# Attention over windows of 3x3 pixels on eight cores: input loads spread over three queues, scores kept in PSUM

## The chip, the cores and the metric

The kernel runs on one Trainium2 chip, on all 8 cores (two dies of four). Each core works on an eighth of the batch, 1024 images of 9x9 pixels and 64 channels in float32, and the cores exchange nothing. The metric is the device time of one execution, in microseconds, of the slowest core. The engines of a core are named as in the profile: PE (TensorE), DVE (VectorE), ACT (ScalarE), POOL (GpSimd) and SP (SyncE, which here only issues DMAs). Each has its own instruction stream and runs it in order; semaphores tie them together.

## What is computed

Cut to what matters. `x` is (8192, 9, 9, 64); the windows are 3x3 with stride 2, so 4x4 of them overlap on an image.

```python
n = group_norm(x, G=32)                            # groups of 2 channels, per image
qkv = einsum('bhwc,oc->bhwo', n, w_qkv)            # 4 heads of 16
q, k, v = heads(windows(qkv))                      # 16 windows, 9 pixels each
attn = softmax(einsum('bhwid,bhwjd->bhwij', q, k) * 16 ** -0.5 + bias)
out = einsum('bhwij,bhwjd->bhwid', attn, v)
canvas = zeros(b, 9, 9, 64)                        # overlapping windows are added up
canvas[:, rows, cols, :] += out
h1 = gelu(layer_norm(einsum('bhwc,oc->bhwo', canvas, w1) + b1) * ln_g + ln_b)
return x + einsum('bhwc,oc->bhwo', h1, w2) + b2
```

## The kernel before

A core goes through its images in 64 steps of 16. The stages of a step lie up to 8 iterations apart: in iteration t the kernel loads x of step t+2, turns and normalises x of step t, projects q, k and v of step t-1, makes scores and softmax of step t-2, turns the attention weights of step t-3 and applies them in t-3 and t-4, sums the overlapping windows of step t-5, works on the hidden layer of step t-6 and stores step t-8. The order on every engine is written out by hand in its `iteration(t)`, so that each engine always has work of several steps in its row. Most stages are cut into two halves, j = 0 and j = 1 (images of one half each), with a buffer and a semaphore of their own; the turns of the weights and `attend` are cut into quarters r = 0 to 3.

The path of a half: PE turns x (`turn_x`, L702) into PSUM; DVE makes the group statistics and subtracts the mean (L569 to L591); POOL takes the power -1/2 (`group_rstd`, L329) and multiplies (`normalise`, L339). PE projects v (L726) and q, k (L712), ACT copies them out (L433, L443, L422). PE makes the scores (`scores`, L744) in the PSUM bank SC, which both halves share. DVE works on them in `shift`: it adds the position bias (L599) and writes the result to an SBUF tile `score`, one for each half; takes the maximum over each row of nine (L602) into `top`; and subtracts it (L609, two instructions) into `prob`. ACT takes the exponential (L449), DVE sums and inverts (L616, L619, in `invert`), POOL multiplies the weights (`weigh`, L355). PE turns them (L761), ACT copies them to `flat` (L456), SP scatters `flat` to `turned` with four DMAs (`place_w`, L259), and PE applies them to v (`attend`, L775). ACT copies the result (L463), SP writes it to DRAM and reads it back in another order (`put_o`, L268, and `get_o`, L275), DVE sums the overlapping windows (L628), PE makes the hidden layer (`hidden`, L798), ACT copies it, POOL squares it (`square_hid`, L365), and so on to the output on PE (L823), the addition on DVE (`add_y`, L653) and the store by SP (L225). v takes a way over DRAM as well (`put_v`, L233, and `get_v`, L249, eight DMAs).

The input of a step comes in three DMAs of 108 KB, each of 432 pieces of 256 bytes (108 partitions by 4), all issued by ACT in `load_x` (L480) after its copy of the last quarter of the weights and ahead of the exponential of half 1. The ring `xin` has four slots; a slot is free when POOL has added the output bias to the old x and put it aside (`add_b2`, L387, semaphore `biased`).

What the PSUM bank SC waits for: `scores(s, j)` on PE waits for `moved[1 - j]`, which DVE raises after the bias add of the other half, since that add copies the scores out of the bank.

```python
after(pe, moved[1 - j], s + j)
pe.wait_ge(q_copied[j], s + 1)
pe.wait_ge(k_copied[j], s + 1)
```

The order of an iteration on SP: `put_o`, `get_v`, `get_o`, `place_w` of half 0, `put_v`, `place_w` of half 1, store. On POOL: `square_hid`, `group_rstd` and `normalise` of half 0, `pixel_rstd` and `widen_rstd` of the hidden layer, `weigh` of half 0, `add_b2`, `group_rstd` and `normalise` of half 1, `weigh` of half 1. On DVE: `shift` of half 0, statistics of x half 0, `add_y` 0, `pixel_var`, `invert` 0, `shift` of half 1, statistics of half 1, `add_y` 1, `invert` 1, `scale_hid`, `sum_canvas`.

Of the kernel before, what the change touches and what calls it, by code (L numbers as in the profile page):

```python
# [7 lines left out]
def build_windowed_attention(nc, x, wqk, wv, bias_tab, w1_rows, b1, ln_g, ln_b, w2_rows, b2, consts, out):  # L8
# [8 lines left out]
    AX = mybir.AxisListType  # L17
# [43 lines left out]
    with ctx:  # L61
# [23 lines left out]
        vd = [sb(f"vd{q}", 4 * 2 * VRUN) for q in range(VRING)]  # L85
        score = [sb(f"score{j}", SCOLS) for j in range(2)]
        prob = [sb(f"prob{j}", ECOLS) for j in range(2)]
# [55 lines left out]
        setup = sem("setup")  # L143
        x_in = [sem(f"x_in{q}") for q in range(XRING)]
        y_out = [sem(f"y_out{q}") for q in range(RING)]
        v_put = [sem(f"v_put{q}") for q in range(2)]
# [72 lines left out]
        @block.sync  # L219
        def _(sp):  # L220
            def store(s):

                for u in range(2):
                    sp.wait_ge(y_added[u], s + 1)
                sp.dma_start(out_v[s], view(xres[s % RING], 0, XROWS, 0, (XPARTS * C, 4), (1, XPARTS * C))).then_inc(y_out[s % RING], 16)  # L225
# [51 lines left out]
            def iteration(t):  # L277
# [10 lines left out]
                if runs(t - LAG_TURN):  # L288
                    place_w(t - LAG_TURN, 1)
                for s in leaving(t):  # L290
                    store(s)

            sp.dma_start(cst[:, :], consts).then_inc(consts_in, 16)
            sp.dma_start(wqk_s[:, :], wqk).then_inc(weights_in, 16)
# [18 lines left out]
        @block.gpsimd  # L313
        def _(pool):
            nc.gpsimd.memset(ident[:, :], 0.0).then_inc(ident_ready, 1)
            pool.wait_ge(ident_ready, 1)
# [5 lines left out]
            for j in range(2):  # L322
                nc.gpsimd.memset(kmask[j][:, :], 0.0).then_inc(k_zero, 1)
            pool.wait_ge(halves_ready, 2)

# [65 lines left out]
            def iteration(t):  # L391
# [10 lines left out]
                if runs(t - LAG_PROJ):  # L402
                    add_b2(t - LAG_PROJ)
                if runs(t):
                    group_rstd(t, 1)
                    normalise(t, 1)
# [6 lines left out]
        def _(act):  # L413
# [61 lines left out]
            def load_x(s):  # L475
                slot = s % XRING

                after(act, biased, s - XRING + 1)
                for n in range(XPARTS):
                    nc.scalar.dma_start(view(xin[slot], 0, XROWS, n * 4 * C, (C, 4), (1, C)), x_v[s][n]).then_inc(x_in[slot], 16)  # L480

# [60 lines left out]
        def _(dve):  # L542
# [51 lines left out]
            def shift(s, j):  # L594


                after(dve, shifted[j], s)
                dve.wait_ge(scored[j], s + 1)
                nc.vector.tensor_tensor(view(score[j], 0, P, 0, (UNIT, 32), (1, UNIT)), view(ps, 0, P, SC, (UNIT, 32), (1, UNIT)),  # L599
                                        view(bias_s, 0, P, 0, (0, 32), (1, UNIT)), ALU.add).then_inc(moved[j], 1)  # L600
                dve.wait_ge(moved[j], s + 1)
                nc.vector.tensor_reduce(view(top[j], 0, P, 0, (2, 32), (1, 2)),  # L602
                                        view(score[j], 0, P, 0, (UNIT, 32), (2, 2), (5, 3), (1, 3)), AX.XY,
                                        ALU.max).then_inc(maxed[j], 1)
# [3 lines left out]
                for w in range(2):  # L608
                    ins = nc.vector.tensor_tensor(view(prob[j], 0, P, w * NT, (18, 32), (3, 3), (1, 3)),  # L609
                                                  view(score[j], 0, P, 2 * w, (UNIT, 32), (5, 3), (1, 3)),  # L610
                                                  view(top[j], 0, P, w, (2, 32), (0, 3), (0, 3)), ALU.subtract)
# [80 lines left out]
        def _(pe):  # L692
            pe.wait_ge(ident_ready, 2)

            def turn_x(s, j):
                if j == 0:
                    pe.wait_ge(x_in[s % XRING], landed(s, XPARTS, XRING))

# [31 lines left out]
            def scores(s, j):  # L730
# [3 lines left out]

                after(pe, moved[1 - j], s + j)
                pe.wait_ge(q_copied[j], s + 1)
# [207 lines left out]
```

## Time and profile before

| | |
|---|---|
| median of 3 runs | 1155.11 us (1153.97 to 1156.25) |
| the profiled execution | 1154.39 us, of which the span of the slowest core is 1152.0 |
| spans of the eight cores | 1140.5 to 1152.1 us |
| PE busy | 1042.8 us, 91% of the span |
| DVE, POOL, ACT busy | 84%, 77%, 75% |
| DMA moved | 216.96 MB, 188 GB/s in the mean |
| granted clock of PE | 0.987 to 0.995 of full speed on the eight cores |

The profile is of one execution and of its slowest core. Busy time counts instructions of the engine itself; the issuing of a DMA is not in it and shows as "issue", or as a row of the engine's queue (ACTq, SPq). Behind a group of instructions stands how long the engine was idle before them and what ended that. An engine's share of busy time is a mean over all stages; which wait ends last is told by the waits and by the chain.

### The profile page before, as it was taken

To read this page: it belongs to the slowest core of one execution; us is meant where nothing else is said; L and a number is where in the kernel's file an instruction comes from. 1 tells how busy PE (TensorE), PEld (TensorE's weight loads), DVE (VectorE), ACT (ScalarE), POOL (GpSimd) and SP (SyncE) were. 2 spreads that over 40 slices of the span, in tenths; PEclk is the share of its full clock that TensorE was granted. 3 is DMA by queue.
4 is the path that set the end of the run, shared out by engine and by line. 5 is a ranking of instruction groups with operands and counts; after the bars stand their busy time and mean duration, and the time that the engine had idled before them with its cause. 6 is when DMAs were issued, how large, how long until landed. Compare 5 with 4: busy or idle time off the path is not lost.

```text
span 1152.0 us, 54421 instructions; the slowest of 8 cores (1140.5 to 1152.1 us)
## 1 busy us (share of the span) xinstructions
PE 1042.8 (91%) x21790; PEld 876.6 (76%) x21790; DVE 963.3 (84%) x2891; ACT 866.5 (75%) x1726; POOL 886.2 (77%) x1163
## 2 busy tenths in 40 slices
PE   8988988999999999999898999899999999999977
PEld 7777877777877777777777777777778777777765
DVE  6988888888889888988888888888988988888732
ACT  4877787787788887778777778778778887877730
POOL 4768778778877877887877887887787787788632
PEclk9999999999999999999999999999999999999997
DMA  3577677778778777877777877777877777786662
GB/s 83 133 178 199 177 190 202 192 193 208 204 198 203 196 195 203 204 198 188 210 178 197 209 192 183 212 197 193 211 194 194 206 203 195 194 213 181 183 165 78
DMA packets 278509, 216.96 MB, mean 188 GB/s; under 512 B 107506, under 2 KB 242162, under 8 KB 278260
## 3 DMA queue, kind: packets, MB, share of 16 engines
q1 hardware_dynamic: 193012, 192.25, 63.1%
q10 hardware_dynamic: 85248, 21.24, 8.4%
q8 instruction: 174, 2.85, 1.1%
q14 instruction: 75, 0.61, 0.2%
HBM read 93.07 MB, written 82.58 MB: 152 GB/s over the span
## 4 chain that ended last, share of the span: by engine, by line
PE 41%; DVE 21%; issue 11%; SPq 10%; ACT 8%; DMA 4%; ACTq 3%; POOL 0%; DVEq 0%
PE ps L775 7%; PE ps L761 6%; PE ps L712 6%; PE ps L744 6%; DVE prob L609 5%; PE ps L823 5%; SPq L249 4%; ACTq L480 3%; PE ps L798 3%; DMA turned<-flat 3%; DVE canvas L628 3%; SPq L259 3%; PE ps L726 3%; PE ps L805 2%; DVE top L602 2%
## 5 line engine op out<-in xcount | busy, mean ns | idle before, releaser
L355 POOL TENSOR_TENSOR wgt<-prob,total 128x144 f32<-128x144 f32 x512 | 254.0, 527 | 4.4 <-DVE total L619 4.4
L443 ACT ACTIVATE kmask<-ps 32x360 f32<-32x360 f32 x512 | 236.2, 461 | 15.7 <-PE ps L712 11.2
L775 PE MATMUL ps<-turned,vd 128*32 128x72 f32 x8192 | 198.7, 236 | 38.1 <-DMA turned<-flat 36.0
L775 PEld LDWEIGHTS ps<-turned,vd 128*32 128x32 f32 x8192 | 161.6, 147 | 63.9 <-DMA turned<-flat 44.8
L609 DVE TENSOR_TENSOR prob<-score,top 128x288 f32<-128x288 f32 x256 | 186.0, 766 | 4.4
L712 PE MATMUL ps<-xn,wqk_s 128*128 128x360 f32 x512 | 178.4, 471 | 8.4 <-ACT vnat L433 8.0
L329 POOL TENSOR_TENSOR gn_rstd<-gn_var,minus_half 128x4 f32<-128x4 f32 x128 | 129.6, 1012 | 63.8 <-DVE gn_var L586 55.1
L449 ACT ACTIVATE prob<-prob 128x576 f32<-128x576 f32 x128 | 88.0, 687 | 113.5 <-issue 66.3
L365 POOL TENSOR_TENSOR hid_sq<-hid 128x324 f32<-128x324 f32 x64 | 54.4, 850 | 151.4 <-ACT hid L473 151.4
L761 PE MATMUL ps<-cst,wgt 128*128 128x128 f32 x1024 | 168.4, 287 | 0.5 <-ACT flat L456 0.5
L422 ACT ACTIVATE qbd<-ps,cst 128x480 f32<-128x480 f32 x256 | 159.2, 677 | 3.2
L369 POOL TENSOR_TENSOR ln_rstd<-ln_var,minus_half 108x12 f32<-108x12 f32 x64 | 145.3, 2270 | 11.9 <-DVE ln_var L638 11.8
L726 PE MATMUL ps<-wv_s,xn 128*90 128x128 f32 x1024 | 136.1, 276 | 6.8 <-ACT kmask L443 5.3
L744 PE MATMUL ps<-kmask,qbd 128*30 128x60 f32 x8192 | 141.8, 222 | 0.0
L339 POOL TENSOR_TENSOR xn<-xc,gn_rstd 128x180 f32<-128x180 f32 x256 | 127.0, 517 | 17.3 <-issue 0.4
L744 PEld LDWEIGHTS ps<-kmask,qbd 128*30 128x30 f32 x8192 | 121.3, 109 | 21.8 <-issue 21.6
L599 DVE TENSOR_TENSOR score<-ps,bias_s 128x480 f32<-128x480 f32 x128 | 83.2, 650 | 62.8 <-PE ps L744 62.7
L653 DVE TENSOR_TENSOR xres<-ps,xres 108x512 f32<-108x512 f32 (+1 forms) x128 | 70.5, 551 | 71.9 <-PE ps L823 71.9
L387 POOL TENSOR_TENSOR xres<-xin,b_row 108x768 f32<-108x768 f32 x64 | 129.8, 2027 | 0.0
L726 PEld LDWEIGHTS ps<-wv_s,xn 128*90 128x90 f32 x1024 | 117.1, 160 | 12.7 <-issue 11.9
L463 ACT ACTIVATE att<-ps 128x288 f32<-128x288 f32 x256 | 104.3, 407 | 29.0 <-PE ps L775 22.1
L761 PEld LDWEIGHTS ps<-cst,wgt 128*128 128x128 f32 x1024 | 108.0, 141 | 19.7 <-issue 0.8
(52 smaller groups left out, 1809.9 us busy)
## 6 DMA issues: line engine op xcount, KB each, us to landing
turned<-flat SPq DMA_DIRECT2D x512, 72.0 KB, 3.7
o_scr<-att SPq DMA_DIRECT2D x128, 288.0 KB, 4.7
canvas<-o_scr SPq DMA_DIRECT2D x64, 576.0 KB, 5.4
vd<-v_scr SPq DMA_DIRECT2D x512, 64.0 KB, 2.8
v_scr<-vnat SPq DMA_DIRECT2D x64, 360.0 KB, 3.9
xin<-in_x ACTq DMA_DIRECT2D x192, 108.0 KB
out_y<-xres SPq DMA_DIRECT2D x64, 324.0 KB
cst<-in_consts SPq DMA_DIRECT2D x1, 131.0 KB, 2.8
```

The costliest lines, as they stand in the source:

```text
L329: nc.gpsimd.tensor_tensor(gn_rstd[:, at], gn_var[:, at], minus_half[:, 0:4], ALU.pow).then_inc(gn_rstd_ready[j], 1)
L355: ins = nc.gpsimd.tensor_tensor(view(wgt[j], 0, P, w * PAIRS * P + hh * KEYS + 2 * w, (BLOCK, 16), (5, 3), (1, 3)), view(prob[j], 0, P, hh ...
L369: nc.gpsimd.tensor_tensor(ln_rstd[0:PART, :], ln_var[0:PART, :], minus_half[0:PART, 0:PARTS * 4], ALU.pow).then_inc(ln_rstd_ready, 1)
L387: nc.gpsimd.tensor_tensor(view(xres[s % RING], 0, XROWS, 0, (C, XPARTS), (XPARTS * C, 4), (1, C)), view(xin[s % XRING], 0, XROWS, 0, (4 * ...
L422: ins = nc.scalar.activation(view(qbd[j], 0, P, h * UNIT, (8 * UNIT, 8), (2 * UNIT, 4), (1, UNIT)), view(ps, 0, P, QB, (GP // 2, 8), (10, ...
L443: ins = nc.scalar.activation(kmask[j][n * 32:n * 32 + 32, n * QCOLS:(n + 1) * QCOLS], ps[n * 32:n * 32 + 32, KB:KB + QCOLS], ACT.Copy)
L609: ins = nc.vector.tensor_tensor(view(prob[j], 0, P, w * NT, (18, 32), (3, 3), (1, 3)), view(score[j], 0, P, 2 * w, (UNIT, 32), (5, 3), (1, ...
L712: ins = nc.tensor.matmul(ps[:, to:to + QCOLS], wqk_s[:, n * P:(n + 1) * P], xn[s % 2][:, j * QCOLS:(j + 1) * QCOLS], start=True, stop=True)
L726: ins = nc.tensor.matmul(view(ps, 0, GP, VK + kk * 4 * C + rr * 4, (VREST // 2, 2 * HD), (1, 4)), xn[s % 2][:, at:at + GP], wv_s[:, :], st ...
L744: ins = nc.tensor.matmul(view(ps, 32 * a, 2 * UNIT, to, (8 * UNIT, 2), (1, 2 * UNIT)), qbd[j][:, at:at + 2 * UNIT], view(kmask[j], 0, P, k ...
L761: ins = nc.tensor.transpose(ps[:, to:to + P], wgt[r // 2][:, at:at + P], order[w])
L775: ins = nc.tensor.matmul(view(ps, 64 * e + 32 * hp, 32, OB + a * 4 * NT, (16 * NT, 2), (1, 4 * NT)), view(vd[s % VRING], 0, P, at, (VREST, ...
```

## The change

It does two things. First, `load_x` is split: ACT issues the first of the three parts of x where it issued all three; POOL issues the second, between `add_b2` and `group_rstd` of half 1, and raises a semaphore of its own, `x_in_mid`; SP issues the third, between `place_w` of half 1 and the store. The first two steps are loaded at the start: by SP ahead of the constants, by POOL behind its memsets. `turn_x` on PE waits for both semaphores.

Second, the tile `score` is gone. The bias add writes its result back into the PSUM bank SC, and the maximum and the two subtractions read it there. The bank is free only after the subtractions, so `scores` on PE waits for `shifted` of the other half in place of `moved`. DVE's own wait for `shifted` ahead of the bias add falls away.

```diff
--- before.py
+++ after.py
@@
-        score = [sb(f"score{j}", SCOLS) for j in range(2)]
@@
+        x_in_mid = [sem(f"x_in_mid{q}") for q in range(XRING)]
@@ SP
+            def load_x(s):
+                slot = s % XRING
+
+                after(sp, biased, s - XRING + 1)
+                nc.sync.dma_start(view(xin[slot], 0, XROWS, 2 * 4 * C, (C, 4), (1, C)), x_v[s][2]).then_inc(x_in[slot], 16)
@@
                 if runs(t - LAG_TURN):
                     place_w(t - LAG_TURN, 1)
+                if runs(t + 2):
+                    load_x(t + 2)
                 for s in leaving(t):
                     store(s)
 
+            load_x(0)
+            load_x(1)
             sp.dma_start(cst[:, :], consts).then_inc(consts_in, 16)
@@ POOL
+            def load_x(s):
+                slot = s % XRING
+
+                after(pool, biased, s - XRING + 1)
+                nc.gpsimd.dma_start(view(xin[slot], 0, XROWS, 1 * 4 * C, (C, 4), (1, C)), x_v[s][1]).then_inc(x_in_mid[slot], 16)
@@
             for j in range(2):
                 nc.gpsimd.memset(kmask[j][:, :], 0.0).then_inc(k_zero, 1)
+            load_x(0)
+            load_x(1)
             pool.wait_ge(halves_ready, 2)
@@
                 if runs(t - LAG_PROJ):
                     add_b2(t - LAG_PROJ)
+                if runs(t + 2):
+                    load_x(t + 2)
                 if runs(t):
                     group_rstd(t, 1)
@@ ACT
                 after(act, biased, s - XRING + 1)
-                for n in range(XPARTS):
-                    nc.scalar.dma_start(view(xin[slot], 0, XROWS, n * 4 * C, (C, 4), (1, C)), x_v[s][n]).then_inc(x_in[slot], 16)
+                nc.scalar.dma_start(view(xin[slot], 0, XROWS, 0 * 4 * C, (C, 4), (1, C)), x_v[s][0]).then_inc(x_in[slot], 16)
@@ DVE
-                after(dve, shifted[j], s)
                 dve.wait_ge(scored[j], s + 1)
-                nc.vector.tensor_tensor(view(score[j], 0, P, 0, (UNIT, 32), (1, UNIT)), view(ps, 0, P, SC, (UNIT, 32), (1, UNIT)),
+                nc.vector.tensor_tensor(view(ps, 0, P, SC, (UNIT, 32), (1, UNIT)), view(ps, 0, P, SC, (UNIT, 32), (1, UNIT)),
                                         view(bias_s, 0, P, 0, (0, 32), (1, UNIT)), ALU.add).then_inc(moved[j], 1)
                 dve.wait_ge(moved[j], s + 1)
                 nc.vector.tensor_reduce(view(top[j], 0, P, 0, (2, 32), (1, 2)),
-                                        view(score[j], 0, P, 0, (UNIT, 32), (2, 2), (5, 3), (1, 3)), AX.XY,
+                                        view(ps, 0, P, SC, (UNIT, 32), (2, 2), (5, 3), (1, 3)), AX.XY,
                                         ALU.max).then_inc(maxed[j], 1)
@@
                     ins = nc.vector.tensor_tensor(view(prob[j], 0, P, w * NT, (18, 32), (3, 3), (1, 3)),
-                                                  view(score[j], 0, P, 2 * w, (UNIT, 32), (5, 3), (1, 3)),
+                                                  view(ps, 0, P, SC + 2 * w, (UNIT, 32), (5, 3), (1, 3)),
                                                   view(top[j], 0, P, w, (2, 32), (0, 3), (0, 3)), ALU.subtract)
@@ PE
-                    pe.wait_ge(x_in[s % XRING], landed(s, XPARTS, XRING))
+                    pe.wait_ge(x_in[s % XRING], landed(s, XPARTS - 1, XRING))
+                    pe.wait_ge(x_in_mid[s % XRING], landed(s, 1, XRING))
@@
-                after(pe, moved[1 - j], s + j)
+                after(pe, shifted[1 - j], s + j)
```

How the rows stand on POOL from `weigh` of half 0 to `weigh` of half 1 of one iteration, first before:

```order
L355 TENSOR_TENSOR wgt0<-prob0,total0 128x16x3x3 x4
L387 TENSOR_TENSOR xres4<-xin2,b2_row 108x3x4x64
L329 TENSOR_TENSOR gn_rstd<-gn_var,minus_half 128x4
L339 TENSOR_TENSOR xn1<-xc1,gn_rstd 128x4x45 x2
L355 TENSOR_TENSOR wgt1<-prob1,total1 128x16x3x3 x4
```

and in the changed kernel, of another iteration:

```order
L373 TENSOR_TENSOR wgt0<-prob0,total0 128x16x3x3 x4
L405 TENSOR_TENSOR xres0<-xin2,b2_row 108x3x4x64
L329 DMA xin1<-in_x 108x4x64
L347 TENSOR_TENSOR gn_rstd<-gn_var,minus_half 128x4
L357 TENSOR_TENSOR xn1<-xc1,gn_rstd 128x4x45 x2
L373 TENSOR_TENSOR wgt1<-prob1,total1 128x16x3x3 x4
```

The load stands behind the bias add, and everything of half 1 behind the load. On SP from `place_w` of half 1 to that of half 0 in the next iteration, before:

```order
L259 DMA turned1<-flat1 32x576 x4
L225 DMA out_y<-xres0 108x4x192
L268 DMA o_scr0<-att0 64x9x128 x2
L249 DMA vd2<-v_scr1 16x4x256 x8
L275 DMA canvas0<-o_scr0 128x1152
L259 DMA turned0<-flat0 32x576 x4
```

and in the changed kernel:

```order
L265 DMA turned1<-flat1 32x576 x4
L225 DMA xin0<-in_x 108x4x64
L231 DMA out_y<-xres4 108x4x192
L274 DMA o_scr0<-att0 64x9x128 x2
L255 DMA vd2<-v_scr1 16x4x256 x8
L281 DMA canvas0<-o_scr0 128x1152
L265 DMA turned0<-flat0 32x576 x4
```

The load has moved in ahead of the store, and with it ahead of all that follows up to `place_w` of half 0.

## Rows read from the trace of the kernel before

**Rows 1.** The profile page's first line: the span.
```profile
span 1152.0 us, 54421 instructions; the slowest of 8 cores (1140.5 to 1152.1 us)
```
**Rows 2.** Windows from 100 to 1080 us: busy us of each engine, sum and mean.
```profile
sum 980.00, PE 903.10 PEld 756.22 DVE 862.05 ACT 779.34 POOL 796.50; mean PE 180.62 PEld 151.24 DVE 172.41 ACT 155.87 POOL 159.30
```
**Rows 3.** The profile page's chain that ended last, shares of the span.
```profile
PE 41%; DVE 21%; issue 11%; SPq 10%; ACT 8%; DMA 4%; ACTq 3%; POOL 0%; DVEq 0%
```
**Rows 4.** Waits, 200 to 1050 us: waiter, releaser, us in total, times, longest.
```profile
POOL hid_sq L365 <- ACT hid L473: 106.5, 50, 4.0
ACT prob L449 <- issue: 54.0, 29, 2.5
...
PE ps L798 <- DVE canvas L628: 41.6, 48, 1.3
...
PE ps L775 <- DMA turned<-flat: 13.0, 20, 2.6
...
PE ps L712 <- ACT vnat L433: 6.5, 21, 0.8
```
**Rows 5.** Waits of SP's queue, 200 to 1050 us, same columns.
```profile
SPq L224 <- DVE xres L653: 23.0, 38, 1.0
```
**Rows 6.** One line's instructions: count, ns min/median/max, first and last start (L387: 200 to 1050).
```profile
L387 POOL TENSOR_TENSOR xres<-xin,b_row x50: 1833/2052/2068, 212.8 to 1045.8; 108x768 f32<-108x768 f32 x50
...
L609 DVE TENSOR_TENSOR prob<-score,top x256: 441/618/1767, 28.1 to 1092.9; 128x288 f32<-128x288 f32 x128
...
L591 DVE TENSOR_TENSOR xc<-ps,gn_ag x128: 479/482/491, 11.4 to 1064.7; 128x324 f32<-128x324 f32 x128
...
L480 ACTq DMA_DIRECT2D xin<-in_x x192: 307/711/1537, 0.7 to 1029.2; - x192
```
**Rows 7.** Timeline: start, duration in us, instruction, count [idle before it, releaser].
```profile
601.72 0.66 DVE L599 TENSOR_TENSOR score<-ps,bias_s 128x480 f32<-128x480 f32 x1 [0.87 <-PE ps L744]
...
603.19 1.95 DVE L609 TENSOR_TENSOR prob<-score,top 128x288 f32<-128x288 f32 x2
...
604.79 2.06 POOL L387 TENSOR_TENSOR xres<-xin,b_row 108x768 f32<-108x768 f32 x1
...
610.82 1.07 PE L798 MATMUL ps<-canvas,w_bd 128*64 128x128 f32 x20 [0.78 <-DVE canvas L628]
...
612.16 0.83 DVE L609 TENSOR_TENSOR prob<-score,top 128x288 f32<-128x288 f32 x2
...
612.56 1.02 POOL L365 TENSOR_TENSOR hid_sq<-hid 128x324 f32<-128x324 f32 x1 [1.47 <-ACT hid L473]
```
**Rows 8.** The same timeline, SP's place_w and what stands around it.
```profile
604.70 2.40 SPq L259 DMA_DIRECT2D turned<-flat  x4
...
606.03 0.79 PE L775 MATMUL ps<-turned,vd 128*32 128x72 f32 x32
606.36 0.69 ACT L449 ACTIVATE prob<-prob 128x576 f32<-128x576 f32 x1 [1.73 <-issue]
...
607.34 1.09 PE L744 MATMUL ps<-kmask,qbd 128*30 128x60 f32 x64
...
607.67 0.32 SPq L225 DMA_DIRECT2D out_y<-xres  x1
...
616.98 2.42 SPq L259 DMA_DIRECT2D turned<-flat  x4
...
621.18 2.53 SPq L259 DMA_DIRECT2D turned<-flat  x4
...
623.52 0.78 PE L775 MATMUL ps<-turned,vd 128*32 128x72 f32 x32 [0.93 <-DMA turned<-flat]
```
**Rows 9.** Timeline of the start, first turn of x and its first reader.
```profile
6.14 0.47 PE L702 MATMUL ps<-ident,xin 108*128 108x108 f32 x3
...
9.95 0.63 DVE L569 BATCH_NORM_STATS2 gn_st<-ps 128x6 f32<-128x81 f32 x4
```
**Rows 10.** The profile page's DMA issues: count, KB each, median us from issue to landing.
```profile
turned<-flat SPq DMA_DIRECT2D x512, 72.0 KB, 3.7
```

## The prediction

> **What bounds the kernel now.** I read the busy times first. Over the steady stretch from 100 to 1080 us PE is busy 903.1 of 980 us, DVE 862, POOL 797, ACT 779 [rows 2]. POOL's bias add of a step (L387) runs 50 times between 212.8 and 1045.8 us, so a step takes 833.0 / 49 = 17.0 us [rows 6]. In one step PE is therefore busy 0.9215 x 17.0 = 15.7 us and idle 1.3; POOL is busy 13.8 and idle 3.2. PE is nearly the bound, and no change outside PE can give more than that 1.3 us.
>
> Next, the waits in the 50 steps between 200 and 1050 us. PE's idle time has three owners: 41.6 us for the canvas sums of DVE (0.83 a step), 13.0 us for the DMAs that place the turned weights (0.26), 6.5 us for ACT's copy of v (0.13) [rows 4]. The chain of work that ended last says the same: beside PE's 41% stand DVE 21%, SP's queue 10%, issue 11% and ACT's queue 3% [rows 3]. So three loops have almost the same length: PE with DVE, PE with SP's transfers, PE with ACT.
>
> *The DVE loop.* PE finishes the scores of half 1, DVE starts the bias add at 601.72, does maximum and subtraction, the statistics of x, the output add, the inversion, `scale_hid` and the canvas sums, and `hidden` on PE starts at 610.82 after 0.78 us idle [rows 7]. In this leg stands the pair of subtractions (L609): 1.95 us, while POOL runs L387 from 604.79. The same pair of half 0 takes 0.83 us at 612.16, where POOL stands idle until `square_hid` begins at 612.56 [rows 7]. One L609 takes between 441 and 1767 ns, while L591, which also reads two tensors, but one of them in PSUM, takes 479 to 491 ns in all of its 128 runs [rows 6], though POOL works through most of them. I conclude that DVE is held up by POOL only where both of its inputs lie in SBUF.
>
> *The SP loop.* It spans two steps. SP starts `place_w` of half 1 at 604.70 and, after store, `put_o`, `get_v` and `get_o`, that of half 0 at 616.98; its last transfer lets `attend` start at 623.52 after PE waited 0.93 us: 18.8 us. From an `attend` of this place (606.03) PE works to the turn whose copy lets SP start the next `place_w` of half 1 at 621.18: 15.15 us [rows 8]. 18.8 + 15.15 = 33.97, just two steps of 17.0. This loop is as tight as the first.
>
> **The change, part by part.**
> (1) *Subtraction from PSUM.* `score` goes, so L609 reads one input from SBUF and one from PSUM. Between L609's fastest, 441 ns for 288 elements, and L591's 482 for 324 lie 1.1 ns an element, so reading PSUM hardly costs extra and an unhindered subtraction stays near 0.44 us, a pair at 0.83 to 0.9. Half 1 saves 1.95 - 0.88 = 1.1 us a step, half 0 loses up to 0.05. The maximum reads PSUM: between 0 and 0.04 us more (0.04 if all of the 41 ns between L591 and L609 were surcharge); I take 0.04. The bias add writes PSUM where it wrote SBUF; no row prices that, I take none, and keep 0.1 for the range. The sum on the DVE leg: 1.1 - 0.04 = about 1.05 us shorter. That is more than the 0.83 us for which PE waits, so this wait goes; DVE is then early by 0.2 us and what is late next is the SP loop.
> By the Trainium skill, VectorE: DVE Perf Modes, section on the TRN2 errata, an operation from PSUM pays 120 cycles before its elements where one from SBUF pays 58, which is 65 ns at 0.96 GHz. Three operations of this leg would then lose 0.19 us together and the saving would be 0.9 instead of 1.05 us, still over 0.83. The L591 row speaks for less.
>
> (2) *The scores' bank is held longer.* PE's `scores` waited for `moved` of the other half (the bias add) and now waits for `shifted` (the last subtraction). Behind it on PE are queued the x transposes, `project_v` and `attend`. Half 1's add starts at 601.72 and its pair ends at 605.14 [rows 7]; PE starts half 0's scores at 607.34 [rows 8]. The margin is 2.2 us, and 3.3 with the shorter pair. The pair of half 0 ends at 612.99. Half 1's scores must end before its next bias add at 601.72 + 17.0 = 618.7, and by L744's 1.09 us start near 617: a margin of 4. Cost: nothing. Without this cover PE would wait for maximum and pair, from the end of the bias add at 602.38 to 605.14 now [rows 7], 1.7 us with the shorter pair.
>
> (3) *ACT issues one load, not three.* One issue takes 0.31 to 1.54 us, median 0.71 [rows 6]. Two go: 1.4 us of ACT. The exponential of half 1 started at 606.36 after 1.73 us of "issue" [rows 8], in all 54.0 us over the 50 steps [rows 4]. It can now start with the end of the subtraction, about 1.3 us sooner, and so can the k and q copies and the v copy behind it. This takes away PE's 0.13 us for v (L712), and it hides ACT from becoming what is late next in the steps with two gelus.
>
> (4) *SP issues one load*, between `place_w` of half 1 and the store. By ACT's rows of the same transfer 0.3 to 1.5 us, I take 0.7. SP ends `place_w` at 604.70 + 2.40 = 607.10 and waits till 607.67 for the output add before it stores [rows 8]; over the 50 steps 23.0 us, 0.46 a step [rows 5]. So 0.46 of the 0.7 lie in that wait, and the SP loop grows by 0.24 (0.14 in the pair shown). The load's 108 KB now go ahead of store and `o_scr` in SP's queue; the same bytes went through ACT's queue at the same moment, so I add nothing for the DMA engines.
>
> (5) *POOL issues one load*, between the bias add and `group_rstd` of half 1. Nothing in the trace shows what that costs POOL. From below: 0.31, the shortest issue by ACT; not less, since work is only added. From above, far off: 4.1 us, two of L387, the 768 elements of which POOL works through in 2.05 [rows 6]. I take 1.5, twice ACT's median, near the lower end since ACT's row is of the same transfer and L387's is of another kind of work. Behind it wait `group_rstd`, `normalise` and `weigh` of half 1, needed by PE a half step or more later, and `square_hid`. POOL idles 106.5 us in 50 steps, 2.1 a step, before `square_hid` alone [rows 4]. So 1.5 us is covered.
> By the Trainium skill, DMA: Bandwidth & Descriptors, sections on latency and on SWDGE vs HWDGE vs iDMA, GpSimd computes such descriptors in software and the first byte leaves after about 1 us, against 0.6 from the other two queues. With 1.0 in place of 1.5 the sum stays the same, since both are covered.
>
> (6) *The start.* PE turns x for the first time at 6.14, but DVE reads the result only at 9.95 [rows 9]. POOL's two loads start after its memsets, so the third piece may land 3.8 us later than now for nothing. No term.
>
> **The sum.** PE's floor is 15.7 us a step. The SP loop was 33.97 for two steps; without the 0.83 for the canvas and the 0.13 for v, and with 0.2 for the load: 33.2, or 16.6 a step. That pair had a late landing: the last of the four issues began near 618.8 and PE was let go at 623.5 [rows 8], 4.7 us later, where the median is 3.7 [rows 10]. With the median it is 32.2, or 16.1. Since PE waits for this loop in only part of the steps I take 16.4. So 0.6 us a step less, over the 57 steps that the steady 980 us hold: 34 us. The profiled execution took 1154.4 us (span 1152.0 [rows 1] and 2.4 around it), 0.7 below the median of 1155.1. 1155 - 34 = **1121 us**.
>
> **Rivals.**
> *A. POOL becomes the bound (slower).* POOL is busy 13.8 us a step; with the cost D of its load and some 0.4 us that it can't help losing between instructions that depend on each other (my estimate) the step is 14.2 + D. That decides from D = 2.8 us on, where the step is back at 17.0; with D = 3.3 it is 17.5 and the time 1155 + 57 x 0.5 = 1183. For it: no row shows POOL issuing, and 324 elements a lane already cost it 1.02 us [rows 7]. Against: it is idle 3.2 us a step. A DVE operation on two SBUF inputs that holds POOL off would lengthen D; L609 is the one beside that place. By the Trainium skill, SBUF — State Buffer, section on the two separate sides, GpSimd can't write such descriptors while VectorE holds the port pair that the two share, and the load would wait for the end of that operation. Chance 0.2.
> *B. SP takes all of it back.* If the load blocks SP for 1.5 us, as ACT's longest issue did, or its bytes hold up store and `o_scr`, the loop is 33.2 + 0.8 and the step again 17.0: 1155. Chance 0.08.
> *C. PE at its floor.* If landings come early enough, a step takes 15.9: 1155 - 57 x 1.1 = 1092, say 1095. The gain in waits is then complete. Chance 0.12.
> *D. L609 stays slow* because POOL holds DVE up on `top` alone. Then DVE's leg loses nothing, only v's 0.13 goes: 1155 - 7 = 1148. Chance 0.04.
>
> **How the numbers follow.** The forecast, 1108 to 1140, has 0.56; A 0.2, B 0.08, C 0.12, D 0.04. Faster by over 0.2% (2.3 us, about what a measurement of this kernel can tell): 0.56 + 0.12 + 0.04 = 0.72. B lies around no change, 0.05 of it within 0.2% and 0.03 slower; with A that makes 0.23 for slower and 0.05 for the same. The range runs from C to most of A: 1096 to 1178.
>
> **What would show it.** Right: L609 pairs of half 1 at 0.83 to 0.95 us; PE no longer idle before `hidden` (L798), more before `attend` (L775) for the turned weights; ACT's "issue" wait gone; POOL's load under 2 us, with `square_hid` still waiting for ACT. Wrong: POOL without idle time and its load at 3 us; PE idle before `scores`, with `shifted` as the releaser; SP's leg from `place_w` of half 1 to that of half 0 over 13 us instead of 12.3.

## Result, and the profile after

| | median us | lowest to highest | ratio to before, 95% interval |
|---|---|---|---|
| before | 1155.15 | 1152.58 to 1162.77 (20 runs) | |
| changed kernel | 1160.22 | 1153.11 to 1169.12 (20 runs) | 1.0048 [1.0032, 1.0065] |

The change makes the kernel 0.5% slower, 5 us. I had forecast 34 us faster. The time lies in the range of 1096 to 1178, but the direction was wrong.

The profiled execution took 1169.1 us, the longest of the twenty, and the rows below are of its slowest core. The page's first line, the chain that ended last by engine and by line, and the granted clock in 40 slices:

```profile
span 1167.3 us, 54296 instructions; the slowest of 8 cores (1131.6 to 1167.3 us)
...
PEclk9989999999988999999999999999999989999987
...
SPq 45%; PE 37%; DMA 11%; issue 5%; ACT 2%; POOL 0%; DVE 0%; POOLq 0%; ACTq 0%
SPq L255 16%; SPq L265 16%; DMA turned<-flat 10%; PE ps L794 7%; SPq L274 6%; PE ps L780 6%; PE ps L763 5%; PE ps L745 5%; PE ps L731 4%; PE ps L842 3%; PE ps L817 2%; PE ps L721 2%; SPq L231 2%; PE ps L849 2%; SPq L225 2%
```

Against [rows 3] the picture has turned. DVE's 21% and ACT's queue are gone, SP's queue rose from 10% to 45%, the landing of the turned weights from 4% to 11%. The waits from 200 to 1050 us (waiter, releaser, us in total, times, longest):

```profile
POOL hid_sq L383 <- ACT hid L493: 91.7, 49, 6.0
...
PE ps L794 <- DMA turned<-flat: 64.0, 37, 3.8
PE ps L817 <- DVE canvas L646: 6.2, 12, 0.9
...
PE ps L731 <- ACT vnat L453: 0.3, 1, 0.3
ACT prob L469 <- issue: 0.2, 1, 0.2
```

PE waited 41.6 us for the canvas sums and 13.0 us for the turned weights [rows 4]; now it is 6.2 and 64.0. The first wait was not removed but exchanged for the second, and together they are 70.2 where they were 54.6. (As a mean over the eight cores the turned weights went from 13.9 to 57.0, and PE's waits of all kinds only from 64.6 to 66.1.) ACT's "issue" of 54.0 us is 0.2. SP's queue, same stretch and columns:

```profile
SPq L238 <- ACT vnat L453: 28.6, 18, 3.9
SPq L263 <- ACT flat L476: 12.9, 20, 0.7
```

These two were 55.0 and 32.5 us before, and the wait for the output add [rows 5] is gone. SP has almost no idle time left, and the idle time that went is filled with issuing. The chain of waits, in order of time (start, us, what), shows it without a gap from the copy of w on ACT on:

```profile
611.61 0.42 ACT flat L476
612.09 0.51 SPq L265
...
613.90 0.58 SPq L265
614.52 0.60 SPq L225
615.12 0.05 issue
615.22 0.49 SPq L231
615.75 0.64 SPq L274
616.43 1.42 SPq L274
617.85 0.05 issue
617.95 1.42 SPq L255
...
624.56 0.33 SPq L281
```

The next `place_w` of half 0 starts at 625.00, 12.9 us after that of half 1; in the pair of [rows 8] it was 12.3. The new load (L225), the store behind it (L231), `put_o`, `get_v` and `get_o` run back to back. The operations that the change touched (count, ns min/median/max, first and last start):

```profile
L627 DVE TENSOR_TENSOR prob<-ps,top x256: 445/454/465, 31.0 to 1106.2; 128x288 f32<-128x288 f32 x128
...
L225 SPq DMA_DIRECT2D xin<-in_x x64: 321/592/1251, 0.8 to 1043.5; - x64
...
L231 SPq DMA_DIRECT2D out_y<-xres x64: 305/516/1752, 133.7 to 1163.6; - x64
...
L329 POOL DMA_DIRECT2D xin<-in_x x64: 812/896/1016, 4.1 to 1041.4; - x64
...
L405 POOL TENSOR_TENSOR xres<-xin,b_row x64: 1802/1812/1855, 22.8 to 1092.1; 108x768 f32<-108x768 f32 x64
```

The subtraction takes 445 to 465 ns in every place, as forecast. POOL's bias add gained from that too: 1.81 us where it was 2.05 [rows 6], so the collision had held up both engines.

**The loop in numbers.** To compare kernels I cut the loop of the prediction at the same three places, from the start times of SP's and PE's instructions, and took means over 48 steady steps and all eight cores. T is a step. The SP leg runs from the first issue of `place_w` of half 1 to the last landing of that of half 0; slack is the time from that landing to `attend`; the PE leg is the rest of two steps.

| | T, mean of cores | T, slowest core | SP leg | its part up to `place_w` of half 0 | slack | PE leg |
|---|---|---|---|---|---|---|
| before | 16.98 | 17.07 | 18.14 | 12.06 | 0.45 | 15.37 |
| changed | 16.97 | 17.22 | 18.90 | 12.75 | 0.24 | 14.79 |

The legs show the trade: the PE leg is 0.58 us shorter, the slack 0.21, and the SP leg 0.76 longer. The mean core is just as fast as before.

### The profile page after: what moved, and what is told of

Its sections match the earlier page's. It is cut to its first block, busy times and chain, and to the rows that moved or that the text cites. A ratio compares the mean times of both kernels' runs of the same rounds, so it can differ in the third digit from the quotient of the medians.

```text
span 1167.3 us, 54296 instructions; the slowest of 8 cores (1131.6 to 1167.3 us)
## 1 busy us (share of the span) xinstructions
PE 1051.3 (90%) x21790; PEld 892.3 (76%) x21790; DVE 925.9 (79%) x2891; ACT 884.9 (76%) x1726; POOL 904.3 (77%) x1227
## 4 chain that ended last, share of the span: by engine, by line
SPq 45%; PE 37%; DMA 11%; issue 5%; ACT 2%; POOL 0%; DVE 0%; POOLq 0%; ACTq 0%
SPq L255 16%; SPq L265 16%; DMA turned<-flat 10%; PE ps L794 7%; SPq L274 6%; PE ps L780 6%; PE ps L763 5%; PE ps L745 5%; PE ps L731 4%; PE ps L842 3%; PE ps L817 2%; PE ps L721 2%; SPq L231 2%; PE ps L849 2%; SPq L225 2%
## 5 line engine op out<-in xcount | busy, mean ns | idle before, releaser
L373 POOL TENSOR_TENSOR wgt<-prob,total 128x144 f32<-128x144 f32 x512 | 227.4, 475 | 3.1 <-DVE total L637 3.1
L387 POOL TENSOR_TENSOR ln_rstd<-ln_var,minus_half 108x12 f32<-108x12 f32 x64 | 145.2, 2269 | 26.2 <-DVE ln_var L656 26.1
L453 ACT ACTIVATE vnat<-ps 90x512 f32<-90x512 f32 x128 | 76.9, 601 | 105.6 <-PE ps L745 103.1
L617 DVE TENSOR_TENSOR ps<-ps,bias_s 128x480 f32<-128x480 f32 x128 | 84.7, 662 | 90.1 <-PE ps L763 90.0
L383 POOL TENSOR_TENSOR hid_sq<-hid 128x324 f32<-128x324 f32 x64 | 46.5, 726 | 140.5 <-ACT hid L493 140.5
L357 POOL TENSOR_TENSOR xn<-xc,gn_rstd 128x180 f32<-128x180 f32 x256 | 138.1, 561 | 17.0
L763 PE MATMUL ps<-kmask,qbd 128*30 128x60 f32 x8192 | 147.7, 227 | 0.0
L763 PEld LDWEIGHTS ps<-kmask,qbd 128*30 128x30 f32 x8192 | 126.8, 113 | 23.0 <-issue 22.8
L476 ACT ACTIVATE flat<-ps 128x288 f32<-128x288 f32 x256 | 106.2, 415 | 26.1 <-PE ps L780 9.9
L745 PEld LDWEIGHTS ps<-wv_s,xn 128*90 128x90 f32 x1024 | 121.9, 164 | 1.6 <-issue 1.1
L405 POOL TENSOR_TENSOR xres<-xin,b_row 108x768 f32<-108x768 f32 x64 | 116.2, 1816 | 0.0
```

The costliest lines, as they stand in the source:

```text
L357: ins = nc.gpsimd.tensor_tensor(view(xn[s % 2], 0, P, j * QCOLS + g * (GP // 2), (GP, PAIRS), (5, SIDE), (1, 5)), view(xc[j], 0, P, 4 * g, ...
L373: ins = nc.gpsimd.tensor_tensor(view(wgt[j], 0, P, w * PAIRS * P + hh * KEYS + 2 * w, (BLOCK, 16), (5, 3), (1, 3)), view(prob[j], 0, P, hh ...
L387: nc.gpsimd.tensor_tensor(ln_rstd[0:PART, :], ln_var[0:PART, :], minus_half[0:PART, 0:PARTS * 4], ALU.pow).then_inc(ln_rstd_ready, 1)
L745: ins = nc.tensor.matmul(view(ps, 0, GP, VK + kk * 4 * C + rr * 4, (VREST // 2, 2 * HD), (1, 4)), xn[s % 2][:, at:at + GP], wv_s[:, :], st ...
L763: ins = nc.tensor.matmul(view(ps, 32 * a, 2 * UNIT, to, (8 * UNIT, 2), (1, 2 * UNIT)), qbd[j][:, at:at + 2 * UNIT], view(kmask[j], 0, P, k ...
```

## Experiments

All ratios are to runs of the kernel before on the same chip (medians 1155 to 1158 us). Three theories stood: that SP's queue is the bound and each issue on it costs its full length; that POOL's new issue delays what follows on POOL; that the load's bytes, not its issue, are in the way of the transfers behind it.

### The scores alone, and the loads alone

`e1_scores_only`, against the changed kernel; `load_x` leaves SP and POOL, and ACT issues all three:

```diff
@@ SP, POOL
-                if runs(t + 2):
-                    load_x(t + 2)
@@ ACT
-                nc.scalar.dma_start(view(xin[slot], 0, XROWS, 0 * 4 * C, (C, 4), (1, C)), x_v[s][0]).then_inc(x_in[slot], 16)
+                for n in range(XPARTS):
+                    nc.scalar.dma_start(view(xin[slot], 0, XROWS, n * 4 * C, (C, 4), (1, C)), x_v[s][n]).then_inc(x_in[slot], 16)
```

> The scores' part of the change alone: ACT issues all three loads again, the biased scores stay in PSUM. Theory S (SP's queue took the gain back, since SP now issues a load in the leg from place_w of half 1 to place_w of half 0): that leg is as before, PE's wait for the canvas sums goes, so the time falls to 1120 to 1140 us and PE's wait for the turned weights stays under 0.7 us a step. Theory P (the longer hold of the scores' bank or the operations on PSUM cost what was gained): 1155 us or more, and PE waits for DVE ahead of scores. Theory Q (POOL's software-made descriptors slow the other transfers): falls as under S, since POOL issues none.

`e2_loads_only`, against the changed kernel; the biased scores go to SBUF again:

```diff
-                nc.vector.tensor_tensor(view(ps, 0, P, SC, (UNIT, 32), (1, UNIT)), view(ps, 0, P, SC, (UNIT, 32), (1, UNIT)),
+                nc.vector.tensor_tensor(view(score[j], 0, P, 0, (UNIT, 32), (1, UNIT)), view(ps, 0, P, SC, (UNIT, 32), (1, UNIT)),
...
-                after(pe, shifted[1 - j], s + j)
+                after(pe, moved[1 - j], s + j)
```

> The loads' part alone: one load each by ACT, POOL and SP, the tile score in SBUF as before. Theory S: SP's leg is longer by the load and nothing is gained on DVE, 1158 to 1172 us. Theory P: the loads are harmless or help, 1150 us or less. Subtraction pairs of half 1 near 2 us again, as before.

Measured: e1 1148.17 us, 0.9929 [0.9899, 0.9959]; e2 1163.06 us, 1.0066 [1.0040, 1.0092]. The scores' part is worth 8 us, less than the 1120 to 1140 that I had expected of e1; the loads' part costs 7. In e1 PE waits 11.7 us for the canvas where it was 41.6 [rows 4], and 26.0 for the turned weights. But ACT, with three loads, is late (waits of e1, 200 to 1050 us, and behind them those of SP's queue):

```profile
ACT prob L461 <- POOL xres L399: 48.7, 26, 2.8
ACT prob L461 <- issue: 39.2, 23, 2.2
```

```profile
SPq L230 <- DVE xres L664: 1.6, 4, 0.5
```

The first of these rows is the wait of the load itself: ACT may reload x only behind POOL's bias add, and stands there. The last row matters most. With no load on SP at all, SP's wait for the output add has shrunk from 23.0 us [rows 5] to 1.6. The SP leg is nevertheless hardly shorter, 18.11 us against 18.14: the store, which now follows `place_w` at once, takes 538 ns in the median where it took 322, and the issues of `get_v` behind it take longer too. In e2, where DVE keeps its slow subtraction, the load itself fills that wait (SP's queue, 200 to 1050 us):

```profile
SPq L231 <- DVE xres L673: 1.1, 4, 0.3
```

Its SP leg is 18.88 us all the same, as long as the 18.90 of the change.

### SP without a load, with one, with two

`e3_sp_free`: SP none, ACT two, POOL one.

```diff
@@ SP
-                if runs(t + 2):
-                    load_x(t + 2)
@@ ACT
-                nc.scalar.dma_start(view(xin[slot], 0, XROWS, 0 * 4 * C, (C, 4), (1, C)), x_v[s][0]).then_inc(x_in[slot], 16)
+                for n in (0, 2):
+                    nc.scalar.dma_start(view(xin[slot], 0, XROWS, n * 4 * C, (C, 4), (1, C)), x_v[s][n]).then_inc(x_in[slot], 16)
```

> The change with SP's load given back to ACT (ACT two, POOL one, SP none). Theory S: SP's leg is as in the kernel before, 1115 to 1135 us. Theory Q (POOL's load is what slows SP's transfers and issues): stays at 1150 to 1165 us, and SP's issues of get_v and place_w stay longer than before. Theory P: stays at 1155 or more.

`e6_sp_two_loads`: SP two, POOL one, ACT none.

```diff
@@ SP
-                nc.sync.dma_start(view(xin[slot], 0, XROWS, 2 * 4 * C, (C, 4), (1, C)), x_v[s][2]).then_inc(x_in[slot], 16)
+                for n in (0, 2):
+                    nc.sync.dma_start(view(xin[slot], 0, XROWS, n * 4 * C, (C, 4), (1, C)), x_v[s][n]).then_inc(x_in[slot], 16)
```

> Dose: SP issues two loads at that place, POOL one, ACT none. With none it was 1141, with one 1160. Theory S: each load on SP costs the same again, so 1172 to 1188 us, SP with hardly a wait left. If the loss came from somewhere else than SP (POOL's load, the bank), the second load costs nothing more: 1155 to 1165.

Measured: no load on SP 1141.23 us, 0.985 [0.9799, 0.990]; one (the change) 1160.22; two 1178.86, 1.0197 [1.0159, 1.0234]. Each load on SP costs 19 us, over 64 steps 0.3 us a step, or 0.6 us for two steps, in which the loop passes SP once: the 0.59 us median of the issue. The SP leg is 18.18 us with none and 18.90 with one. On core 3 of e3 PE waits 34.5 us for the turned weights; on the slowest core of the change it is 64.0.

The two steps of 19 us are rough: by the ratios, each to the kernel before beside it, they are 23 and 17 us. The second load shows less in the SP leg, which is 19.24 us in e6, 0.34 more; the rest of the longer step lies in the PE leg, 15.19 us. e3 missed its range of 1115 to 1135 by 6 us: giving SP's load back does not bring the forecast gain.

### SP's load in another place

`e4_sp_load_early`: SP issues the same load behind `place_w` of half 0.

```diff
@@ SP
                     place_w(t - LAG_TURN, 0)
+                if runs(t + 2):
+                    load_x(t + 2)
                 if runs(t - LAG_PROJ):
                     put_v(t - LAG_PROJ)
                 if runs(t - LAG_TURN):
                     place_w(t - LAG_TURN, 1)
-                if runs(t + 2):
-                    load_x(t + 2)
```

> The change with SP's load moved from behind place_w of half 1 to behind place_w of half 0, ahead of put_v, where SP waited 1.15 us a step for the v copy in the kernel before. Theory S in the form that only the leg from place_w of half 1 to place_w of half 0 counts: 1125 to 1145 us. In the form that the sum of all that SP issues in a step counts: no better than the change, 1153 to 1165.

Measured: 1150.38 us, 0.9934 [0.9909, 0.9959], 10 us better than the change, half of what SP's load costs. The part from `place_w` of half 1 to that of half 0 is 12.17 us again, where the change has 12.75: there the load is out of the leg. It now stands ahead of `put_v` and `place_w` of half 1, where SP still had some wait left, and takes the rest back there (PE waits 54.0 us for the turned weights). Neither of my two ranges, 1125 to 1145 and 1153 to 1165, held: both the place in the leg and the sum of SP's issues count.

### The issue or the bytes

`e5_sp_few_bytes`: as e3, but SP also issues, in the load's place, a DMA of the same 432 pieces with 8 bytes each, into a spare tile; all of x comes by ACT and POOL.

```diff
@@ against e3, SP
+                after(sp, spare_in, 16 * (s - 2))
+                nc.sync.dma_start(view(spare, 0, XROWS, 0, (2, 4), (1, 2)), x_v[s][2][:, :, 0:2]).then_inc(spare_in, 16)
```

> As e3_sp_free (ACT issues two loads, POOL one), but SP issues at the place of its load a transfer of the same 432 pieces with 8 bytes each instead of 256, into a tile that nobody reads. It costs SP the issue without the 108 KB. If the issue slot and the pieces are what SP's leg can't afford: 1155 to 1165 us, like the change. If the bytes ahead of the store and o_scr in SP's queue are what counts: 1138 to 1146, like e3_sp_free (1141). Nothing is left out of the computation.

Measured: 1174.25 us, 1.0161 [1.0129, 1.0193]. SP's line in it:

```profile
L228 SPq DMA_DIRECT2D spare<-in_x x62: 320/538/1264, 8.7 to 1049.3; - x62
```

It takes nearly the 592 ns of the real load, with a thirty-second of the bytes. So the theory of the bytes falls: taking 97% of the bytes away gives nothing back. The run does not tell the issue from its 432 pieces, which stayed. And it is 33 us slower than e3, and above the 1155 to 1165 that I had expected, where one issue accounts for 19. Of the other 14 us I have no proof; ACT still issues two loads here, and that it becomes late in the same steps (37.6 us of "issue" before its exponential) is only a suspicion.

### POOL's part

`e7_pool_two_loads`: SP none, ACT one, POOL two.

```diff
@@ against e3, POOL
-                nc.gpsimd.dma_start(view(xin[slot], 0, XROWS, 1 * 4 * C, (C, 4), (1, C)), x_v[s][1]).then_inc(x_in_mid[slot], 16)
+                for n in (1, 2):
+                    nc.gpsimd.dma_start(view(xin[slot], 0, XROWS, n * 4 * C, (C, 4), (1, C)), x_v[s][n]).then_inc(x_in_mid[slot], 16)
```

> ACT one load, POOL two, SP none. POOL's load took 0.90 us of POOL in every run of it, and POOL waited 1.9 us a step before square_hid. Theory S, with POOL's idle time as cover: as e3_sp_free or a little better, 1132 to 1145 us. If POOL is near to being the bound (rival A of the prediction, at 1.8 us for two): 1150 or more, with the wait before square_hid near zero.

`e11_pool_two_score_sbuf`: e7 with the biased scores in SBUF, the same edit as from the change to e2.

> As e7_pool_two_loads (1143 us: ACT one load, POOL two, SP none), with the tile score in SBUF as in the kernel before. It tells what the scores' part is worth where SP issues no load. Theory S with DVE's leg as the second bound: slower than e7 by 6 to 14 us, 1149 to 1157, with PE's wait for the canvas sums back at 0.5 us a step or more. If the scores' part is worth nothing: 1140 to 1147.

Measured: e7 1143.36 us, 0.9896 [0.9863, 0.9929]; e11 1156.96 us, 0.9985 [0.9951, 1.0020]. A second load on POOL costs nothing that can be told from e3 (1141.23). Its price in e7, and its cover in the waits from 200 to 1050 us:

```profile
L326 POOL DMA_DIRECT2D xin<-in_x x128: 806/815/1016, 4.1 to 1027.1; - x128
```

```profile
POOL hid_sq L380 <- ACT hid L490: 55.0, 40, 3.6
```

POOL still idles 1.1 us a step before `square_hid`. The theory of POOL falls. Between e11 and e7, the scores in PSUM are worth some 10 us by the ratios (14 by the medians) once SP has no load; between e2 and the change, where SP has one, 2 to 3 us, within the intervals. So the same edit is worth more or less by what is late next. The sign that I had expected did not come: PE waits only 8.1 us for the canvas in e11, 0.16 a step and not 0.5.

### Other issues taken off SP

If SP's queue is the bound, any issue will do. `e8_store_by_act` is e7 with the store issued by ACT at the end of its iteration; `e12_change_store_by_act` is the changed kernel, SP's load kept, with the same edit.

```diff
@@ SP
-                for s in leaving(t):
-                    store(s)
@@ ACT
                     copy_q(t - LAG_PROJ, 1)
+                for s in leaving(t):
+                    store(s)
```

> As e7, and the store of a step is issued by ACT at the end of its iteration instead of by SP. If SP's issue time is still the bound with no load on it, taking 0.5 us more away gives 1120 to 1135 us; if PE or ACT is what is late next, no change against e7.

> The change as it is, SP's load included, but the store is issued by ACT. If only the number of slots in SP's queue counts, whichever transfer fills them, this is like e3_sp_free or e7_pool_two_loads: 1138 to 1150 us. If it is the load itself (its reads of DRAM in SP's queue ahead of o_scr) that hurts: 1152 or more.

Measured: e8 1127.58 us, 0.9756 [0.9712, 0.980], 16 less than e7; e12 1147.13 us, 0.9886 [0.983, 0.9942], 13 less than the change. Load for store is an even exchange: e12, with a load and no store on SP, comes to within 4 us of e7, which has a store and no load.

Then the two remaining candidates. `e9_put_o_by_act` moves both issues of `put_o` to ACT ahead of its load, one iteration earlier than SP issued them; they wait in addition until the buffer's old contents have been read:

```diff
@@ against e8, ACT
+                if runs(t - LAG_TURN - 1):
+                    put_o(t - LAG_TURN - 1)
                 if runs(t + 2):
                     load_x(t + 2)
```

> As e8_store_by_act (1128 us), and put_o's two transfers, 2.0 to 2.3 us of SP's time a step, are issued by ACT behind its copy of the last quarter, one iteration earlier. If SP's issue time is still what sets the step: 1090 to 1110 us, PE's wait for the turned weights near zero. If something else is late next (ACT, now with four issues a step, or the DMA engines themselves, so that the issues take as long wherever they stand): 1120 or more, with the waits of PE for the turned weights as before or for ACT's copies in their place.

`e10_get_o_by_act` moves `get_o` to ACT behind the first q copy; SP's next `put_o` but one waits for its landing:

```diff
@@ against e8, SP
                 sp.wait_ge(av_copied[3], s + 1)
+                after(sp, o_in[q], landed(s - 2) if s >= 2 else 0)
@@ ACT
                     copy_q(t - LAG_PROJ, 0)
+                if runs(t - LAG_PUT):
+                    get_o(t - LAG_PUT)
```

> As e8_store_by_act (1128 us), and get_o, one transfer of 576 KB, is issued by ACT behind its q copies of half 0 instead of by SP ahead of place_w of half 0. It takes one slot (0.5 us) and 576 KB of data out of SP's queue right ahead of the transfers that PE waits for. If SP's leg still sets the step: 1108 to 1122 us. If ACT is late next, as when it issued put_o (1204 us): 1130 or more, with PE waiting for ACT's copies. If the DMA engines themselves are what the turned weights wait for, no change: 1124 to 1132.

Measured: e9 1203.95 us, 1.0378 [1.032, 1.0436], where I had expected 1090 to 1110. Its waits, PE's and ACT's, then those of SP's queue, 200 to 1050 us:

```profile
ACT prob L448 <- POOL xres L384: 71.0, 25, 3.2
ACT prob L448 <- issue: 65.0, 23, 3.4
PE ps L743 <- ACT kmask L442: 56.3, 48, 1.8
```

```profile
SPq L232 <- ACT vnat L432: 137.8, 47, 4.8
```

SP's part of the leg did shrink, to 11.16 us, but ACT is late, with two `put_o` issues of 0.65 us in front of its exponential and its own load, which behind them takes 1.73 us in the median where it is 0.31 in the change, and PE waits for its k copy. SP now stands idle. The queue was only moved to the engine that had least to spare.

e10: **1103.30 us, 0.9524 [0.9479, 0.9568]**, 4.8% below the kernel before, and the best of all. It is also below my range of 1108 to 1122: SP's part of the leg shrinks by 0.60 us against e8, which is worth 17 us, and the medians part by 24; what gave the rest is not shown. `get_o` costs ACT 0.35 us in a place where it has room; its waits of PE and of SP's queue from 200 to 1050 us, and its sum of busy time from 100 to 1080 us:

```profile
PE ps L792 <- DMA turned<-flat: 32.7, 31, 2.1
```

```profile
SPq L232 <- ACT vnat L434: 46.6, 32, 3.2
```

```profile
sum 980.00, PE 929.71 PEld 788.64 DVE 800.24 ACT 805.49 POOL 861.15; mean PE 929.71 PEld 788.64 DVE 800.24 ACT 805.49 POOL 861.15
```

PE is busy 930 of 980 us, where it was 903 [rows 2]. T is 16.11 us as a mean over the cores.

## Why the prediction was wrong

**The step that failed is (4) of the change, with its entry in the sum.** I counted SP's wait for the output add, 0.46 us a step [rows 5], as cover for the load, and entered 0.24 for the SP leg; the runs gave 0.76 in this kernel, 0.72 between e3 and the change. Two things were wrong in it.

- *The wait was no cover.* Here is SP's time from `place_w` of half 1 to that of half 0, us in a step, from the same 48 steps and eight cores (`put_o` and `get_o` hardly change; the first column has the short gap in front of every issue in it):

| | wait before the store | load | store | `get_v` | `place_w` of half 1 |
|---|---|---|---|---|---|
| before | 0.51 | | 0.38 | 5.18 | 2.62 |
| e1, scores alone | 0.17 | | 0.51 | 5.25 | 2.66 |
| e2, loads alone | 0.16 | 0.65 | 0.52 | 5.36 | 2.69 |
| changed | 0.11 | 0.61 | 0.55 | 5.34 | 2.76 |

  In e2 the load did fill the wait, by 0.35 us, just as I had counted. But the other issues became 0.39 us longer, and the leg grew by the whole load. Waiting in the queue was exchanged for issuing. Why the issues become longer is not shown.
- *The cover was counted while another edit took it away.* The wait ended with the output add on DVE, and step (1) makes DVE 1 us earlier. In e1, with nothing added to SP, the wait is 1.6 us instead of 23.0: it was gone before the load came. This was an error of the working, but it did not cost much, since e2, where DVE is no earlier, has nearly the same SP leg.

So the load costs its whole length each time the loop passes SP, some 19 us. Rival B, "SP takes all of it back", is what happened, and I gave it 0.08. I also made it depend on an issue of 1.5 us, when the ordinary 0.6 is enough where the wait gives no cover. The sign that I had named for it, over 13 us from `place_w` to `place_w`, is 12.9 in the pair shown and 12.75 in the mean.

**The sum, term by term, in two steps** (the loop's own unit; mean over the cores):

| term | forecast | found | difference |
|---|---|---|---|
| SP leg | +0.24 | +0.76 | 0.52 |
| PE leg (canvas 0.83, v 0.13) | -0.96 | -0.58 | 0.38 |
| landings with the median, slack | -0.45 | -0.21 | 0.24 |
| two steps | -1.17 | -0.03 | 1.14 |

1.14 / 2 x 57 steps = 33 us, the whole of the missed gain. The SP leg holds 15 of it, the PE leg 11, the landings 7.

- *PE leg.* The canvas wait did not vanish but left 6.2 us, 0.12 a step (8.4 us as a mean over the cores). The other 0.2 us are not shown to have one cause. The granted clock fell from 0.989 to 0.974 as a mean over the cores, which on some 14.5 us of PE work would be 0.2 us (an estimate from these two); but PE is busy 15.6 us a step in both kernels.
- *Landings.* I took 1.0 us off one pair's leg because its landing was late, then drew back to less than half of that. The mean leg before was 18.14 us, not 18.8, so one pair was a poor base. The slack could give only 0.21.

Even without the load on SP the forecast would have missed: e3 and e7 stand at 1141 and 1143 where the same sum gives 1114 (1121 - 0.12 x 57).

**The other steps.**

- *(1), the subtraction from PSUM:* right in its cost and effect. 445/454/465 ns over all 256, 0.82 us a pair where that of half 1 took 1.95 [rows 7], no pair held up, though more than 100 of them run beside `weigh`. It took the canvas wait down from 41.6 to 6.2 us. But I had named the wrong POOL instruction. The pair began at 603.19, and POOL was then in `weigh` of half 0 (timeline before):

```profile
602.89 1.94 POOL L355 TENSOR_TENSOR wgt<-prob,total 128x144 f32<-128x144 f32 x4
```

  The bias add L387 starts only at 604.79 [rows 7], behind most of the pair. Over all cores 480 pairs took more than 1.5 us; in 465 of them the first subtraction ran beside `weigh`, and in 14 more beside L387. By the Trainium skill, SBUF — State Buffer, section on its two separate sides, a VectorE operation with two SBUF inputs and a GpSimd operation that reads SBUF exclude each other for a whole instruction; the trace agrees, in both directions, with 1.95 to 0.82 us for DVE's pair and 2.05 to 1.81 for POOL's add. By the Trainium skill, VectorE: DVE Perf Modes, section on the TRN2 errata, each of these operations would be 65 ns dearer from PSUM (an estimate from its 120 cycles against 58 at 0.96 GHz). The runs do not bear that out: beside an idle POOL the subtraction takes 457 ns in the median from SBUF in e2 and 457 from PSUM in the change.
- *(2), the bank held longer:* right. No wait of PE for `shifted` stands in the trace.
- *(3), ACT:* right. The issue wait is 0.2 us and the wait for v 0.3. Its second half, that this keeps ACT from being late next, shows in e1: with three loads and the scores changed, ACT waits 88 us.
- *(5), POOL:* right in kind, 0.90 us where I took 1.5, and hidden; e7 hides two. Rival A, with the 0.2, did not happen.
- *(6), the start:* wrong, and small. I gave it no term. PE's first turn waited for POOL's piece, and the first reader on DVE began at 12.21 us instead of 9.95 [rows 9] (timeline of the start):

```profile
4.08 1.83 POOL L329 DMA_DIRECT2D xin<-in_x  x2
...
11.40 0.78 PE L721 MATMUL ps<-ident,xin 108*128 108x108 f32 x3 [4.80 <-DMA xin<-in_x]
...
12.21 0.70 DVE L588 BATCH_NORM_STATS2 gn_st<-ps 128x6 f32<-128x81 f32 x4 [2.17 <-PE ps L721]
```

That is 2.3 us on this core, and still there at the first `place_w`, 44.2 against 41.8 us; as a mean over the cores it is 1.2 us there and 1.4 at `place_w`. POOL issues behind its memsets, and PE can start only 7.3 us after that.

**Why slower, and not the same.** The mean core is not slower: its span is 1147.7 us over the 20 executions of the changed kernel, and 1148.9 over the 44 executions of the kernel before that were taken beside the experiments, the later start included. The time is that of the slowest core, and its span went from 1155.1 to 1159.5 us in the same executions. So the 5 us are a wider spread of the cores. In the profiled executions the slowest core's step went from 17.07 to 17.22 us, with the mean at 16.98 and 16.97. Why the spread became wider stays open.

By the Trainium skill, Perfetto Trace Analysis, section on what DMA-bound means, a kernel can be bound by the sequencer that issues DMAs, seen as a track of solid DMA slices, which is descriptor generation and no movement of data. This trace agrees: SP is such a track from 612.09 us on, its queue has 45% of the chain, and in e5 the pieces cost the same with few bytes in them.

## What to carry to other kernels

A wait in an issuing queue is not cover until a run shows it: here 0.35 us of waiting went and 0.39 us of longer issues came. And ask of each wait that is to hide something who ends it, and whether another edit of the same change moves that end. An issuing queue is an engine like the others; when its chain is as long as the loop, add up the length of its issues, each with what it takes right behind another, and move issues to wherever a measured idle time stands (here store and `get_o` to ACT and two loads to POOL, which with the scores' part gave 4.8%), not to the engine that is late next. Take a loop's legs as means over many steps and cores, since one pair can be 0.7 us off.

## What was not expected of the hardware

- **An issue takes longer behind another.** The store: 322 ns in the median behind a wait, 516 in the change and 538 in e1 with the same bytes directly behind a load or `place_w` (403 in e6, the least). `put_v`: 329 and 537. ACT's load: 307 in the change, 1730 in e9 behind the two issues of `put_o`. So removing a wait in a queue gives less than its length. Why, I did not test.
- **PE's clock fell with long waits, not with more waiting.** Over 200 to 1050 us, as means over the cores, PE waited 64.6 us before and 66.1 in the change, but the longest wait of any core went from 2.6 to 4.6 us, and the mean granted clock from 0.989 to 0.974. In e9 PE waited 96.6 us, never longer than 1.9, and the clock was 0.989. That the long waits are the cause is not tested.
- **Odd cores are mostly the longer ones.** Cores 1, 3, 5 and 7 against 0, 2, 4 and 6: 4.1 us longer as a mean over the 44 executions of the kernel before, 5.9 over the seven of e1, 9.0 over the twenty of the change; in single executions from -3 to 22, and in e9 they are not longer. POOL issues no load in the first two, so it is not what parts them. The cause stays open.
- **POOL's issue is short and steady,** 0.81 to 1.02 us for 432 pieces in all kernels, where ACT's for the same transfer ran from 0.31 to 1.54, median 0.71, three in a row [rows 6], and from 0.31 to 0.59, median 0.31, alone.
